# A transformer tower with experts on one core: earlier slot clears, shared statistics, a last batch routed in six banks

## The diff under test

- Six expert slots are cleared before the first layer norm and 26 right after it; the first slot clears the other 32.
- In slots k = 1 and 2, one set of statistics serves both the layer norm between the blocks and the one that follows it: `norm_both` on GpSimd takes the second scale from the same variance, normalises `hb` into `G` itself, and ScalarE writes `N` from `hb`. The second set of `bn_stats` and ScalarE's nine `norm0` activations go.
- The normalisation is spread, one chunk to a turn (`n1` to `n8`, `n0`); in slots 1 and 2 it and the projections stand at earlier steps (`EARLY`). The order is q0, k0, q1, k1 in all slots.
- The values run two steps behind the scores (`LAG = 2`). Numerator and denominator of a head are added in one VectorE operation.
- The last batch uses the six banks of `ps` in place of turns on `psX`; VectorE does its statistics, GpSimd only the power; logits are read from PSUM; the running sums of the ranks are matmuls into one bank. It has its own rows `x2z`, so the scatter of the batch before may still run, and is split in two.
- The class chunk scatters 16 rows in place of 128. The first two experts' `w1` are loaded before the wait for the scatter.

```diff
+LAG = 2
+CLS_ROWS = 16
+CLEARED_0, CLEARED_1 = 6, 26
...
-    "stat0a": 7, "stat0b": 8, "stat0c": 9, "norm0a": 13, "norm0b": 14, "norm0c": 15,
-    "e0": 14, "e1": 15, "stat1a": 16, "stat1b": 17, "stat1c": 18, "norm1a": 22, "norm1b": 23, "norm1c": 25,
-    "nt0": 24, "nt1": 26, "q0": 28, "q1": 29, "k0": 31, "k1": 32, "ntc": 34, "qc": 36, "ck": 38,
+    "stat0a": 7, "stat0b": 8, "stat0c": 9,
+    "e0": 14, "e1": 15, "stat1a": 16, "stat1b": 17, "stat1c": 18,
+    "n1": 22, "n2": 22, "n3": 22, "n4": 23, "n5": 23, "n6": 24, "n7": 24, "n8": 25, "n0": 26,
+    "nt0": 24, "nt1": 26, "q0": 28, "k0": 29, "q1": 31, "k1": 32, "ntc": 34, "qc": 36, "ck": 38,
...
+EARLY = {
+    "n1": 13, "n2": 14, "n3": 15, "n4": 16, "n5": 17, "n6": 18, "n7": 20, "n8": 21, "n0": 22,
+    "nt0": 18, "q0": 20, "k0": 22, "nt1": 23, "q1": 26, "k1": 29, "ntc": 30, "qc": 31, "ck": 34, "cc": 36,
+}
+def step(name, k):
+    return EARLY.get(name, STEP[name]) if k in (1, 2) else STEP[name]
...
-                        if c >= 1:
-                            values(n, w, h, c - 1)
+                        if c >= LAG:
+                            values(n, w, h, c - LAG)
...
+            def norm_both(z):
+                w = (z.k - 1) % 2
+                link = chain(pool, "bothlink", BOTH_LINKS, 2 * z.pair + (z.k - 1))
+                pool.wait_ge(s["st"], 2 * z.n + 2)
...
+                link(pool.tensor_scalar(v[1], v[0], 1.0 + EPS, EPS * EPS, ALU.mult, ALU.add))
+                link(pool.tensor_tensor(v[4], v[1], k[0], ALU.pow))
+                link(pool.tensor_tensor(v[7], v[6], v[4], ALU.mult))
+                pool.tensor_tensor(v[3], v[7], k[4], ALU.mult).then_inc(s["ln"], 2)
+                link(pool.tensor_tensor(v[5], v[2], k[0], ALU.pow))
+                link(pool.tensor_tensor(G[:, w], hb[:, w], v[6].unsqueeze(2).broadcast_to([P, NT, D]), ALU.subtract))
+                pool.tensor_tensor(G[:, w], G[:, w], v[5].unsqueeze(2).broadcast_to([P, NT, D]), ALU.mult
+                                   ).then_inc(s["normg"], 1)
...
-            norm(4 * B - 1)
-            pool.wait_ge(s["x2"], B)
-            pool.tensor_tensor(G[:, 1], G[:, 1], hb[:, 1], ALU.add).then_inc(s["res"], 1)
-            running(B - 1)
-            ranks(B - 1, Outside(2 * B).turn("posb"))
-            scatter(B - 1)
+            pool.wait_ge(s["lvar"], 1)
+            pool.tensor_tensor(sm[:, 4, :], sm[:, 0, :], consts[:, 0, :], ALU.pow).then_inc(s["lpow"], 1)
+            scatter(B - 2, some=range(5, NT), first=False)
+            scatter(B - 1, x2z, residual=True)
...
+            pe_.wait_ge(s["lohs"], 1)
+            before = run[:, NT:NT + 1, :]
+            rest = ps[:, 5, :].rearrange("p (c e) -> p c e", e=E)
+            pe_.matmul(rest, ones_bf[:, :], before.broadcast_to([P, NC, E]), start=True, stop=False)
+            for c in range(NC):
+                pe_.matmul(rest[:, c:, :], ones_bf[:, :], ohs[:, c:c + 1, :].broadcast_to([P, NC - c, E]),
...
+            pool.wait_ge(s["x"], 16)
+            clear_slots(0, CLEARED_0)
             norm_next(Outside(-1))
+            clear_slots(CLEARED_0, CLEARED_0 + CLEARED_1)
```

More of the change, by code:

```diff
@@ L80, in turns @@
         names += (EMBED if k in (3, 0) else ()) + PREPARE
-    order = [(STEP[n], 1, n) for n in names]
+    order = [(step(n, k), 1, n) for n in names]
     order += [(NC * h + 1, 0, "tm%d" % (h + 2)) for h in range(H) if nxt or h + 2 < H]
@@ L289, in build @@
         TAKEN_0 = 1024
+        LP = {n: i + 1 for i, n in enumerate(("tv", "oc", "ct0", "ct1", "o0", "o1", "xa", "xc", "lga", "lgc", "xb",
+                                              "lgb", "posa", "posb"))}
         def bank_free(u):
@@ L422, in load_up @@
                 sp.dma_start(w1t[i], w1[bass.ds(e * D, D), :]).then_inc(s["wa%d" % i], 16)
+            sp.wait_ge(s["attended"], 1)
+            for i in range(2):
+                load_up(i, i)
+            sp.wait_ge(s["scat"], 16 * B * NT * TOPK)
             def load_slots(e, i):
@@ L674, in _ @@
             z = Outside(2 * B)
[L675 to L680, removed]
+            for c in range(NC - LAG, NC):
+                values(z.n - 1, 1, H - 1, c)
+            last = 2 * B
+            pe_.wait_ge(s["xfree"], z.base)
+            pe_.wait_ge(s["p1u"], UNITS * last + TAKEN_0)
+            pe_.wait_ge(s["avs"], last * H)
@@ new lines, in _ @@
+            for i in range(2):
+                mm = pe_.transpose(ps[:, 0, i * P:(i + 1) * P], avs[:, 1, i * P:(i + 1) * P], ident[:, :])
+            mm.then_inc(s["lp"], 1)
+            pe_.matmul(ps[0:1, 3, 0:D], clc[:, 1:2], wo[:, 1, :], start=True, stop=True).then_inc(s["lp"], 1)
+            pe_.wait_ge(s["ctx"], last * H)
+            for i in range(2):
+                for c in range(4):
+                    mm = pe_.transpose(ps[:, 1 + i, c * P:(c + 1) * P],
+                                       U[:, 1, 4 * i + c, :, :].rearrange("p h c -> p (h c)"), ident[:, :])
+                mm.then_inc(s["lp"], 1)
@@ new lines, in _, with tokens_to_columns @@
+            for i in range(2):
+                pe_.wait_ge(s["lc" if i else "la"], 1)
+                for c in range(4):
+                    mm = pe_.matmul(ps[:, 4 + i, c * P:(c + 1) * P], ctxT[:, 1 + 4 * i + c, :], wo[:, 1, :],
+                                    start=True, stop=True)
+                mm.then_inc(s["lp"], 1)
+            def tokens_to_columns(chunks, bank):
+                for i, c in enumerate(chunks):
+                    mm = pe_.transpose(ps[:, bank, i * P:(i + 1) * P], xz[:, c, :], ident[:, :])
+                mm.then_inc(s["lp"], 1)
@@ new lines, in logits @@
+            def logits(chunks, bank):
+                for i, c in enumerate(chunks):
+                    mm = pe_.matmul(ps[:, bank, i * E:(i + 1) * E], ctxT[:, c, :], wrt[:, :], start=True, stop=True)
+                mm.then_inc(s["lp"], 1)
+            pe_.wait_ge(s["lx"], 1)
+            tokens_to_columns(range(1, 5), 0)
+            tokens_to_columns((0,), 3)
+            pe_.wait_ge(s["la"], 2)
+            logits(range(1, 5), 2)
+            pe_.wait_ge(s["la"], 3)
+            logits((0,), 4)
@@ L682, in _ @@
+            for c in range(NC):
+                mm = pe_.matmul(rest[:, c, :], lower[:, :], ohs[:, c + 1, :], start=False, stop=(c == NC - 1))
+            mm.then_inc(s["lp"], 1)
+            pe_.matmul(ps[:, 1, 0:E], lower[:, :], ohs[:, 0, :], start=True, stop=False)
+            pe_.matmul(ps[:, 1, 0:E], ones_bf[:, :], run[:, NT, :], start=False, stop=True).then_inc(s["lp"], 1)
             pe_.wait_ge(s["attended"], 1)
@@ L858, in act_slot @@
                             turn_maxima(z, z.n + 1, h + 2 - H, "tm%d" % (h + 2))
[L859 to L860 removed]
+                        for name in ("ct0", "ct1"):
+                            if z.prev and t == step(name, z.k):
                                 finish(z, name)
                         for name in ACT_PREPARE:
[L863 removed]
+                            if z.nxt and t == step(name, z.k):
                                 prepare(z, name)
                         for name in ACT_ROUTE:
[L866 removed]
+                            if z.prev and z.k in (3, 0) and t == step(name, z.k):
                                 route(z, name)
@@ L1154, in dve_slot @@
                             for name in DVE_ROUTE:
-                                if t == STEP[name]:
+                                if t == step(name, z.k):
                                     route(z, name, rlink)
@@ L1163, in _ @@
             qlink = chain(dve, "qclink", QC_LINKS, 0)
-            for name in EMBED + DVE_PREPARE:
+            for name in EMBED + STATISTICS + DVE_PREPARE:
                 prepare(z, name, qlink)
@@ L1174, in _ @@
             z = Outside(2 * B)
[L1175 to L1184, removed]
@@ L1193, in _ @@
-            for name in DVE_ROUTE:
-                route(z, name, rlink)
+            link = chain(dve, "lz", Z_LINKS, 0)
+            n = z.n - 1
+            row, columns = G[:, 1], [ps[:, 4 + i, :].rearrange("p (c d) -> p c d", d=D) for i in range(2)]
+            dve.wait_ge(s["lp"], LP["tv"])
+            dve.wait_ge(s["ut"], n * H + H)
+            v4 = ps[:, 0, 0:2 * P].rearrange("p (i j e) -> p j i e", i=2, j=4)
+            link(dve.tensor_tensor(Ux[:, :, :].rearrange("p (j i) e -> p j i e", i=2), v4[:, :, :, 0:C + 1],
+                                   Ut[:, :, H - 1, :].rearrange("p (j i) e -> p j i e", i=2), ALU.add))
@@ new lines, in _ @@
+            dve.wait_ge(s["normn"], NT * z.n)
+            dve.wait_ge(s["lacc"], 1)
+            dve.bn_stats(st[:, 0, :], row[:, 0, :])
+            for i in range(2):
+                dve.wait_ge(s["lp"], LP["o%d" % i])
+                cs = slice(1 + 4 * i, 5 + 4 * i)
+                dve.tensor_tensor(row[:, cs, :], columns[i], row[:, cs, :], ALU.add).then_inc(s["lacc"], 1)
+                dve.wait_ge(s["lacc"], 2 + i)
+                for c in range(1 + 4 * i, 5 + 4 * i):
```

(105 more changed lines are left out.)

186 lines of the change are left out of this document (106 added, 80 removed).

## The computation

```python
h = L0_tok(x) ; h = concatenate([cls_tok, h])           # 8 x 1025 x 128
h = h + attn(layernorm(h), qkv_w, qkv_b, out_w, out_b)
x = layernorm(h)                                        # input of the second block
x1 = layernorm(x) * ln1_g + ln1_b
x = x + attention(x1 @ wq, x1 @ wk, x1 @ wv) @ wo
x2 = layernorm(x) * ln2_g + ln2_b                       # input of the experts
gate_v, gate_i = top_k(softmax(x2 @ wr), 2)
pos = rank of each (token, choice) within its expert    # cumulative sum of one-hot rows
buf[gate_i, pos] = x2                                   # where pos < 512
y = gelu(buf @ w1 + b1) @ w2 + b2
h = h + x + sum_k(y[gate_i, pos] * gate)
```

## Where the time went without the edit

| | |
|---|---|
| time, median of 3 runs | 2698.5 us (2691.1 to 2702.34) |
| time of the profiled execution | 2688.88 us |
| span of the profile | 2687.1 us |
| TensorE matmul busy | 2320.4 us, 86% |
| VectorE busy | 1968.6 us, 73% |
| ScalarE busy | 1617.2 us, 60% |
| GpSimd busy | 812.5 us, 30% |
| granted TensorE clock, mean | 0.947 |

### One profiled run, no edit

How to read it: one execution, slowest core, us unless ns; L and a number is a source line. 1 busy time by engine, 2 the same in 40 slices (tenths; PEclk the granted TensorE clock), 3 DMA queues, 4 the chain that set the end, 5 groups by cost and what they waited for, 6 DMA issues and landing times. The chain is left out here.

```text
span 2687.1 us, 60087 instructions
## 1 busy us (share of the span) xinstructions
PE 2320.4 (86%) x17992; PEld 1258.4 (47%) x17992; DVE 1968.6 (73%) x4809; ACT 1617.2 (60%) x3289; POOL 812.5 (30%) x1230
## 2 busy tenths in 40 slices
PE   3879999988889999898999998989999269999992
PEld 2334333343434344343333343434333169999992
DVE  2768788888878787888788887878786236656555
ACT  1257777666677777676777666677778024344340
POOL 2032110316130112524110315230112545565562
PEclk9989999999999999999999999999899579999996
DMA  1344212121213112221202121302110234344446
GB/s 38 71 149 127 45 22 46 28 48 46 48 27 54 32 34 47 45 45 28 49 18 48 31 47 34 53 14 42 25 26 3 58 101 123 120 138 125 131 138 217
DMA packets 116566, 169.45 MB, mean 63 GB/s; under 512 B 32231, under 2 KB 68203, under 8 KB 116288
## 3 DMA queue, kind: packets, MB, share of 16 engines
q1 hardware_dynamic: 95488, 130.37, 21.0%
q0 software_dynamic: 20800, 35.68, 4.0%
HBM read 70.61 MB, written 60.99 MB: 49 GB/s over the span
## 5 line engine op out<-in xcount | busy, mean ns | idle before, releaser
L917 DVE TENSOR_REDUCE mxu<-ps 128x1 f32<-128x512 f32 x2048 | 1334.4, 682 | 336.7 <-PE ps L482 325.4
L845 ACT ACTIVATE pr<-ps 128x512 f32<-128x512 f32 x2048 | 1114.2, 594 | 384.7 <-PE ps L499 366.2
L482 PE MATMUL ps<-kst,qst 64*128 64x512 f32 x2048 | 817.6, 475 | 36.4 <-DVE mxu L917 11.8
L499 PE MATMUL ps<-qst,kst 64*128 64x512 f32 x2048 | 818.7, 469 | 17.6 <-ACT pr L845 17.4
L509 PE MATMUL psV<-pr,vt 128*32 128x256 f32 x8192 | 681.2, 405 | 6.2 <-ACT avs L754 3.9
L482 PEld LDWEIGHTS ps<-kst,qst 64*128 64x128 f32 x2048 | 336.1, 193 | 384.1 <-DVE mxu L917 276.0
L499 PEld LDWEIGHTS ps<-qst,kst 64*128 64x128 f32 x2048 | 334.1, 191 | 37.1 <-ACT pr L845 34.8
L509 PEld LDWEIGHTS psV<-pr,vt 128*32 128x32 f32 x8192 | 166.0, 110 | 367.1 <-issue 239.0
L1338 POOL TENSOR_TENSOR Ut<-vcb,pck 128x128 f32<-128x128 f32 x128 | 51.4, 409 | 852.4 <-ACT pck L738 841.9
L1423 POOL DMA_INDIRECT shares<-hb,oidx x256 | 256.8, 1003 | 82.6 <-issue 82.6
L711 PE MATMUL ps<-ctxT,pr 128*128 128x128 f32 x2048 | 240.7, 276 | 0.8 <-DMA ctxT<-in_w 0.4
(11 more groups left out here) (231 smaller groups left out, 2628.1 us busy)
## 6 DMA issues: line engine op xcount, KB each, us to landing
slots_in<-zero POOLq DMA_DIRECT2D x64, 264.0 KB, 4.7
N<-slots_in SPq DMA_DIRECT2D x64, 264.0 KB
qst<-qh SPq DMA_DIRECT2D x256, 64.0 KB
kst<-kh SPq DMA_DIRECT2D x256, 64.0 KB
nT<-in_w SPq DMA_DIRECT2D x64, 256.0 KB, 2.8
ctxT<-in_w SPq DMA_DIRECT2D x64, 256.0 KB
shares<-zero POOLq DMA_DIRECT2D x36, 256.0 KB, 2.6
qst<-ql SPq DMA_DIRECT2D x128, 64.0 KB
```

Source lines behind the costliest of these rows:

```text
L482: pe_.matmul(ps[:, 3 + u % 3, :], qst[half, h // 2, c * P:(c + 1) * P], kst[half, h // 2, 512 * i:512 * i + 512], start=True, stop=True).t ...
L499: pe_.matmul(ps[:, u % 3, :], kst[half, h // 2, c * P:(c + 1) * P], qst[half, h // 2, 512 * i:512 * i + 512], start=True, stop=True).then_ ...
L845: act.activation(pr[:, t % 4, 512 * i:512 * i + 512], ps[:, (2 * t + i) % 3, :], ACT.Exp, scale=SCALE).then_inc(s["exp"], 1)
L917: dve.tensor_reduce(mxu[:, w, h, c, i:i + 1], ps[:, 3 + u % 3, :], AX_X, ALU.max).then_inc(s["p1u"], 1)
```

## On the chip

Change in run time: -2.8%.

The changed kernel takes 2620.59 us (median of 4 runs, 2615.1 to 2623.48) against 2696.86 us (median of 4 runs): a ratio of 0.9715, 95% interval 0.9688 to 0.9742. The time was forecast at 2640 us. The profiled execution took 2615.1 us.

What follows compares the result with a forecast made beforehand. The prediction took TensorE to bound the attention slots and the tail to be serial. Its terms, 25 + 8 + 23 + 2 = 58 us, led from 2698.5 to about 2640 us, range 2608 to 2670 us.

Steps and rivals of the forecast that it cites:

- the attention slots: Attention slots, bound by TensorE: the change takes over a third of its small idle waits, 25 us.
- the first slot: First attention slot, where all clears of the expert slots ran: half of the clears leave it, 8 us.
- the tail: Serial chain from the last statistics to the last batch's first scatter: 48.8 us becomes 26 us, minus 23 us.
- earlier weights and a short scatter: Before the experts: first two experts' weights loaded earlier and the short class scatter, worth 2 us.
- The fear that the early clears would hold up the copies at the start: Before the first slot: clears, 264 KB each, run against the copies that stack q and k; part of the slower case.
- the three kinds of waits that the forecast named: TensorE's idle pieces in the slots: normalised rows 14.5 us, projection splits about 30 us, score banks 17.0 us.
- The forecast's way to the other side: Early clears delay copies; earlier middle-slot turns meet unready results, some 5 us per slot: about 2715 us; slower given 0.04.

## Afterwards

### Why the prediction was right, and where it was short

The forecast was a sum of four gains, 25 us in the attention slots, 8 us in the first slot, 23 us in the tail and 2 us for earlier weights and a short scatter: 58 us. Measured are 76 us by the medians, 73.7 us between the spans of the two profiled executions. Of the 18 us by which the gain exceeded the sum, 17 lie in one term, the attention slots. Nothing was forecast for the last slot, which became 2.2 us longer.

**The tail (23 us forecast, 21.9 us measured): right.** The forecast read a serial chain from the end of the statistics to the first scatter of the last batch, 48.8 us, and put 26 us in its place; it became 26.9 us. With the old tail alone put back into the changed kernel the chain took 48.3 us and the kernel 2641.21 us.

**The first slot (8 us forecast, 10.2 us measured): right.** The forecast took the first slot's lower share of TensorE for the price of the clears of the expert slots, and half of them left it. The clears held up one copy of k, for which TensorE waited 9.3 us; it waits 1.2 us now. With all clears put back into the first slot it waited 10.8 us, that slot was 9.8 us longer, and the kernel took 2624.43 us, a rise that the spread of the times doesn't resolve by itself. The fear that the early clears would hold up the copies at the start did not come true: the first mark stands at 62.9 us in place of 63.6.

**The attention slots (25 us forecast, 42.1 us measured): the right direction, mis-sized.** The forecast added up small waits of TensorE and counted on a good third of them. TensorE's idle time did fall by about what was forecast: by 19.3 us in the eight middle slots (k = 1 and 2 of every four) and by 4.2 us in the six others, 23.5 us. The step that didn't hold is that what the change can take there is TensorE's idle time, so that its busy time would stay. The busy time fell by 17.6 us in the middle slots, with the same matmuls. In part that is the clock: TensorE spent 64.9 us of these slots at the lower of its two levels (1.2 in place of 2.4 GHz), 85.3 us before. At half a microsecond of busy time for each microsecond there, the price between two kernels that differ by one pass on ScalarE (61.5 us more at the lower clock, 30.9 us more busy time), that is an estimated 10 of the 17.6 us; what made the rest is not known. On matmul busy time the Trainium skill, Trainium Kernel Development and Optimization, section Performance Expectations, says that it "is a bad metric for how close a kernel is to roofline", because matmuls are pipelined. This trace agrees that it is no fixed measure of the work, with 892.2 us and 874.6 us for the same 7,286 matmul records in the eight slots.

The choice of pieces was wrong, too. Of the three kinds of waits that the forecast named, those for normalised rows went, and those for the score banks fell from 17.0 to 9.2 us, but the waits for the splits of q and k, the largest, stayed at 29.7 us against 29.4: alternating q and k moved them to other matmuls. The waits for VectorE's row maxima, which the forecast did not name, rose from 11.8 to 19.9 us. That the idle time fell by so nearly 25 us is therefore in part luck.

**The main cause** of the gain in the middle slots, the largest of all, is the pass of nine activations that left ScalarE there, together with the wait for GpSimd that stood ahead of it. A kernel with the whole change, but with the turns of the middle slots at the steps of the other slots, took 2606.7 us; with a pass of that size put back into it where the old one had stood, it took 2649.71 us, 43 us more, and its middle slots 974.3 us in place of 930.2 (982.5 in the kernel before). By these traces all else that the change took out of the middle slots is worth some 8 us. Where the pass read only constants and so waited for nobody, the time rose by 26 us, give or take 10 (by the ratios to the kernel before, measured together with each), and the middle slots by 19.9 us.

ScalarE was busy for 73% of these slots before (712.6 of 982.5 us), so by its busy share the pass should fit. But it stands in line ahead of the exponentials that free the score banks. With the pass put back, three activations in a row behind a wait of 2.63 us for GpSimd's vectors left TensorE without a free bank for 2.83 us, and after that hole it ran at the lower clock: a granted clock of 0.54 in the 5 us that begin 3 us after it, and matmuls of 0.50 us took 0.79. In the kernel before, at the same place, the wait was 1.64 us, the hole 1.78 us and a matmul behind it 0.79 us. All of TensorE's waits for score banks that ScalarE still read, 17.4 us in the kernel before, were 3.0 us without the pass and 17.0 us with it. Of the 44.1 us that the pass cost in the eight middle slots, 13.2 us were idle time of TensorE and 30.9 us busy time, with 92.2 us at the lower clock in place of 30.7. With the pass but without its wait it was 41.0 us, and no single wait for such a bank was longer than 0.5 us: the clock's part of the price hangs on the wait more than on the work. The Trainium skill, TensorE: Matmul & The Clock Gate, section What's actually happening, says that the slow state is the default and that activity releases it. The trace agrees behind this hole, where the granted clock was 0.54 over 5 us of busy TensorE and 1.00 in the next 5; in the last slot of the changed kernel it does not show, with 0.50 over 15 us in which TensorE's rows are busy throughout.

**The earlier steps gave nothing.** The forecast's way to the other side was that the earlier turns of the middle slots meet results that aren't ready. In part they do: ScalarE waits 10.8 us for the vectors of the shared statistics. With these turns at the steps of the other slots the kernel took 2606.7 us, a ratio of 0.9694 against 0.9715, and its eight middle slots 930.2 us against 945.6, with 30.7 us at the lower clock against 64.9; the intervals of the ratios overlap, so a loss by the earlier steps is likely, not shown.

**The values two steps behind** the scores are not shown to be worth anything: with one step in their place the kernel took 2620.8 us, a ratio of 0.9751 against 0.9715 with overlapping intervals. The slots that have the lag and the new order, but not the shared statistics, became shorter by 5.2 us in six.

**Earlier weights and the short class scatter (2 us forecast, 0.4 us measured): too much.** From the first scatter of the last batch to the first matmul with the experts' weights it is 30.1 us, 30.5 us before. TensorE's first work for the experts waits for their rows (31.98 us of idle time, ended by the load from `slots_in`), not for the weights, and the 18 scatters are still issued one after another, 16 of them at 1.28 us each.

Not tried: the spreading of the normalisation, the dropped second statistics on VectorE and the single operation for numerator and denominator by themselves, and the six banks of the tail apart from the earlier scatter. How much of the clock's part would show in another execution is not known, since the slots were cut from one trace of each kernel: the traces with and without the pass lie 51 us apart, the medians 43.

### What to carry to other kernels

An engine at 60 or 73% can be the one to relieve, if its extra work stands in line ahead of what feeds TensorE: look for the longest run of other work between two exponentials, and what it waits for, not at the busy share. When holes of some microseconds go, count with TensorE's busy time as well: read the granted clock in small windows behind each hole before taking matmul time as fixed. A turn moved earlier must be checked against the chain that feeds it; otherwise the wait moves onto an engine that others depend on.

### What the runs showed of the hardware that was not expected

A hole of 2.83 us in TensorE's work was followed by 5 us with a granted clock of 0.54, and one of 1.78 us in the kernel before by matmuls of 0.79 us in place of 0.50, so that such a hole cost more than its own length: over eight slots the pass that made them cost 13.2 us of TensorE's idle time and 30.9 us of longer busy time.

In the last slot of the changed kernel the granted clock was 0.50 from 2020 to 2035 us, although TensorE's rows are busy throughout; what it ran there were almost only scores and values. The kernel before had 1.00 from 2050 to 2085 us, where it ended the same work. First the changed kernel, then the one before:

```profile
2020.00:2025.00 5.00, 5.00 (x29) 1.59 (x28) 1.35 (x1) 3.24 (x7) 2.52 (x3) 0.50 0.00 0
2075.00:2080.00 5.00, 5.00 (x42) 2.01 (x42) 4.01 (x22) 4.21 (x8) 1.01 (x3) 1.00 0.00 0
```

The stretch from the last mark to the end of the statistics took 2.2 us longer than before, with 133.7 us of TensorE's busy time in place of 127.9. What set the clock there is not known: both kernels stood idle for some 1.7 us shortly before, at the same turn.
